# Queries and keys projected transposed and rotated from the accumulators, attention by pairs of key steps with expert and output work between them

## The chip, the cores and the metric

The kernel runs on the 8 cores of one Trainium2 chip, each core on its own two of 16 sequences, with no traffic between cores. A core has TensorE (PE, matmuls from SBUF into the accumulators, PSUM), VectorE (DVE), ScalarE (ACT), GpSimd (POOL) and SyncE (SP), which here only issues DMAs. Each engine works through its own instructions in program order and waits on semaphores. The metric is the device time of the slowest core in microseconds; less is better.

## What is computed

Per core: T = 4096 tokens (two sequences of 2048), width 1024, 16 heads of 64, causal attention, and a gate that sends each token to 2 of 8 experts. Cut to what matters:

```python
xn = layernorm(x)                                  # float16
Q, K, V = xn @ qw, xn @ kw, xn @ vw                # 16 heads of 64
Q, K = rope(Q), rope(K)                            # pairs (2i, 2i+1) turned by the position
score = Q @ K.T / 32, causal mask, softmax
s = softmax(score) @ V, merged @ ow
logits = xn @ Wg.T;  vals, sel = top_k(logits, 2);  w = softmax(vals)
y = w0 * (xn @ We[sel0].T + be[sel0]) + w1 * (xn @ We[sel1].T + be[sel1])
out = x + s * silu(y)
```

## The kernel before, in words

All instructions are written out by Python loops; `W(engine, fn, waits, inc)` appends one to the list of its engine, so the order of an engine is the order in which the code emits. DMAs go out on SyncE's queue (`dma("sync", ...)`) or GpSimd's.

**Layer norm, gate, routing** (lines 340 to 610). 32 tiles of 128 tokens are normed, stored to `xn_sp`, and turned by TensorE into `xnT` (L413). Then 768 small matmuls give the gate logits (L454), and a chain of VectorE instructions gives the top two experts, and for every token and choice its row in a list sorted by expert (`pos1i`, `pos2i`); the list is cut into NSLOT = 71 tiles of 128 rows, each of one expert.

**Projection** (lines 616 to 757), by token tile: 48 matmuls give queries, keys and values with tokens on partitions (L668). ScalarE copies them out (L674 to L682), VectorE rotates the queries (L701 to L715), GpSimd the keys (L726 to L742), with cosine and sine tiles that are loaded for each token tile. Results go to `q_sp`, `k_sp`, `v_sp`. In each tile the normed rows are also loaded again and scattered to their places in `xs_sp` by two indirect DMAs (L629), on GpSimd's queue. A barrier ends the stage.

**Attention** (L1006 to L1097), for 16 head pairs `hu`, four query groups `qg` of 512 and key steps `kc` of 128: 640 steps, of which 256 lie on the diagonal and are narrower. `score` makes two matmuls (L1014), one per head, against keys from `kz`, where the other head's 64 rows are zero; ScalarE takes the exponential of both (L1025); on a diagonal step GpSimd multiplies with the mask (L1032); `pv`, two steps later, makes two matmuls with the values (L1050). At a unit's end `tail_a` and `tail_b` divide by the sums and store to `at_sp`. `kz` is filled from a transposed load of the keys by two VectorE copies (`split_k`, L795).

**Expert and output work** are whole tiles in the list `fills`, run between attention steps from step 160 on, a quarter of a tile per step: `moe_tile` (16 matmuls with the weights `wcol` of the tile's expert, L848, two copies, L866, a store to `y_sp`), then `g_tile` (bias matmuls, L913, gathered rows of `y_sp` weighted, L923 and L928, SiLU, L936), then `o_tile` (16 matmuls with `ow`, L977, and the product with the gate). The second sequence's 16 `o_tile`s follow after attention. The 16 expert-weight columns `wcol` (converted from float32 by the DMA, on GpSimd's queue) are loaded after the projection, since SBUF is full before; `load_xs` loads four tiles of rows in eight transposing DMAs.

## Time and profile before

| | us |
|---|---|
| median of 3 runs | 2272.1 (2267.92 to 2289.02) |
| the profiled execution, slowest core (4) | 2264.4 |
| spans of the eight cores in it | 2194.8 to 2264.4 |

| engine | busy us | share of the span | instructions |
|---|---|---|---|
| TensorE | 1473.5 | 65% | 6890 |
| VectorE | 891.5 | 39% | 1333 |
| ScalarE | 921.9 | 41% | 1387 |
| GpSimd | 686.6 | 30% | 711 |

The shares are means over stages with different limits, so the rows below give the stages apart. Matmuls are pipelined: a busy TensorE in the table is not one at its peak, and the time from the start of one matmul to the start of the next tells more than a matmul's own duration. The chain of work that ended last passes through TensorE for 33% of the span, VectorE 21%, "issue" (time in which an engine waited for nothing that the profile shows) 15%, ScalarE 12%, DMA 11%.

### The profile page before, as it was taken

The page shows a single profiled execution, that of the slowest core. Times are in us where ns is not written, and L with a number is a line of the kernel's source. Part 1 is how long each engine was busy: PE and PEld are TensorE (multiplying, and loading weights), DVE is VectorE, ACT ScalarE, POOL GpSimd, SP SyncE. Part 2 cuts the span into 40 slices and gives each one's busy share as a digit, 9 for nine tenths or more (in the row PEclk, how much of TensorE's full clock was granted, in tenths as well). Part 3 has the DMA queues.
Part 4 walks back from the last instruction along what each step waited for, and adds up shares of the span by engine and source line. Part 5 has one row for each costly group of instructions (what it writes and reads, how often), then busy time and mean ns, then how long its engine had stood idle before and what let it go on. Part 6 is the DMA issues. An engine that isn't in the chain of part 4 may idle for free.

```text
span 2264.4 us, 24779 instructions; the slowest of 8 cores (2194.8 to 2264.4 us)
## 1 busy us (share of the span) xinstructions
PE 1473.5 (65%) x6890; PEld 609.3 (27%) x6890; DVE 891.5 (39%) x1333; ACT 921.9 (41%) x1387; POOL 686.6 (30%) x711
## 2 busy tenths in 40 slices
PE   0222618777787770007778898999889577665769
PEld 0111503323233220002223343333333122211224
DVE  1666264556555552001222323332323355454216
ACT  0655112121212120007887454555555445465860
POOL 1100015777777776002211111110110423232210
PEclk9999999889888885558999999999999698776889
DMA  5322013333434347992114535534652856353116
GB/s 169 97 85 75 25 38 103 136 141 123 154 130 146 125 152 125 129 144 60 46 45 115 143 118 142 138 103 135 151 142 87 283 194 188 130 176 119 45 47 242
DMA packets 252016, 280.06 MB, mean 124 GB/s; under 512 B 154640, under 2 KB 187408, under 8 KB 251872
## 3 DMA queue, kind: packets, MB, share of 16 engines
q1 hardware_dynamic: 210976, 178.04, 27.8%
q0 software_dynamic: 40912, 100.43, 16.8%
q8 instruction: 65, 1.06, 0.2%
q14 instruction: 63, 0.52, 0.1%
HBM read 138.90 MB, written 120.91 MB: 115 GB/s over the span
## 4 chain that ended last, share of the span: by engine, by line
PE 33%; DVE 21%; issue 15%; ACT 12%; DMA 11%; SPq 5%; POOL 4%; DVEq 1%; ACTq 0%; POOLq 0%
PE PC L848 11%; ACT AR L1025 8%; DMA AR<-c_sin 7%; PE PV L1050 7%; PE PC L977 5%; PE PA L1014 4%; PE PB L1014 3%; SPq L277 3%; DVE AR L705 3%; DVE AR L707 3%; DVE AR L715 2%; DVE AR L709 2%; SPq L276 2%; POOL AR L1032 2%; DVE m L344 2%
## 5 line engine op out<-in xcount | busy, mean ns | idle before, releaser
L1050 PE MATMUL PV<-AR 128*128 128x512 f16 (+3 forms) x1280 | 363.0, 368 | 214.3 <-POOL AR L1032 164.4
L1025 ACT ACTIVATE AR<-PA 128x1024 f16<-128x1024 f32 x320 | 299.8, 937 | 375.1 <-PE PA L1014 370.8
L1032 POOL TENSOR_TENSOR AR<-AR,tri 128x256 f16<-128x256 f16 x256 | 179.5, 712 | 792.9 <-ACT AR L1025 785.3
L1025 ACT ACTIVATE AR<-PB 128x1024 f16<-128x1024 f32 (+1 forms) x320 | 271.8, 849 | 221.7 <-PE PB L1014 202.8
L848 PE MATMUL PC<-wcol,AR 128*128 x1136 | 269.7, 392 | 20.9 <-DVE AR L866 10.4
L1014 PE MATMUL PA<-AR 128*128 128x512 f16 (+1 forms) x640 | 191.1, 382 | 135.0 <-DMA AR<-q_sp 52.3
L668 PE MATMUL PA<-AR 128*128 128x512 f16 x512 | 194.1, 467 | 103.9 <-ACT AR L682 103.2
L866 DVE COPY AR<-PC 128x512 f32<-128x512 f32 x142 | 97.3, 691 | 340.0 <-PE PC L848 263.8
L1050 PEld LDWEIGHTS PV<-AR 128*128 128x128 f16 x1280 | 119.2, 101 | 376.7 <-issue 283.4
L668 PE MATMUL PC<-AR 128*128 128x512 f16 x512 | 211.7, 413 | 0.0
L1014 PE MATMUL PB<-AR 128*128 128x512 f16 (+2 forms) x640 | 175.0, 357 | 10.3 <-ACT AR L1025 10.3
L1074 DVE COPY AR<-PV 64x512 f32<-64x512 f32 x64 | 43.6, 681 | 308.6 <-PE PV L1050 308.4
L848 PEld LDWEIGHTS PC<-wcol,AR 128*128 128x128 f16 x1136 | 113.5, 101 | 160.7 <-issue 52.3
L668 PE MATMUL PB<-AR 128*128 128x512 f16 x512 | 156.2, 385 | 0.0
L413 PE MATMUL PC<-idn,AR 128*128 128x128 f16 x256 | 54.3, 264 | 136.1 <-DVE AR L424 102.8
L977 PE MATMUL PC<-AR 128*128 128x512 f16 x512 | 124.4, 405 | 22.5 <-DMA AR<-at_sp 15.5
L1014 PEld LDWEIGHTS PA<-AR 128*128 128x128 f16 x640 | 50.2, 100 | 246.7 <-issue 226.7
L674 ACT CAST AR<-PA 128x512 f16<-128x512 f32 x32 | 18.8, 586 | 230.6 <-PE PC L668 83.7
L701 DVE TENSOR_TENSOR AR<-AR 128x512 f32<-128x512 f16 x32 | 22.2, 693 | 220.7 <-DMA AR<-c_sin 206.2
L668 PEld LDWEIGHTS PA<-AR 128*128 128x128 f16 x512 | 55.2, 112 | 198.1 <-issue 162.1
L682 ACT CAST AR<-PC 128x512 f16<-128x512 f32 x64 | 38.5, 601 | 164.4 <-DMA v_sp<-AR 164.4
L923 DVE SCALAR_TENSOR_TENSOR AR<-AR,w,PC 128x512 f32<-128x512 f32 x64 | 45.0, 744 | 106.7 <-PE PC L913 51.2
(139 smaller groups left out, 1899.9 us busy)
## 6 DMA issues: line engine op xcount, KB each, us to landing
y_sp<-AR SPq DMA_DIRECT2D x71, 512.0 KB, 3.0
wcol<-we POOLq DMA_DIRECT2D x16, 1024.0 KB, 84.5
...
```

What stands on the lines that cost most here:

```text
L277: return e.dma_start(out, in_)
L413: W("tensor", lambda e, q=q, c=c, bp=bp: e.transpose(tp16[bp][:, :], xn16[q][:, c * 128:(c + 1) * 128], idn[:, :]), waits=[("eV", tok[("xc ...
L668: e.matmul(o_, lhs, rhs, start=(c == 0), stop=(c == NCH - 1)),
L705: W("vector", lambda e, se_=se_, sn_=sn_: e.tensor_mul(rh(rt[1][:, :]), se_[:, :, 1, :], sn_), inc="eV")
L707: W("vector", lambda e, se_=se_, sn_=sn_: e.tensor_mul(rh(rt[2][:, :]), se_[:, :, 0, :], sn_), inc="eV")
L848: mi = e.matmul(PG[:, :], xb[:, c * 512 + ti * 128: c * 512 + (ti + 1) * 128], wcol[2 * c + half][:, bass.ds(cur["v"], 512)], start=(c == ...
L866: W("vector", lambda e, b=b, half=half, PG=PG: e.tensor_copy(ysb[b][:, half * 512:(half + 1) * 512], PG[:, :]), waits=[("eT", mm), ("sys%d ...
L977: e.matmul(PCs[half][:, :], aT[b][:, c * 512 + ti * 128: c * 512 + (ti + 1) * 128], owS[:, c * D + half * 512: c * D + (half + 1) * 512], ...
L1014: qg=qg: e.matmul(PS[:, 512 * p2 + w0:512 * p2 + 512], kz[p2][:, kc * 128:(kc + 1) * 128], qT[b][:, qg * 512 + w0:(qg + 1) * 512], start=T ...
L1025: W("scalar", lambda e, PS=PS, sb=sb, w0=w0: e.activation(vw_(expb[sb], w0, 512), vw_(PS, w0, 512), AF.Exp, scale=SC), waits=[("eT", C["eT ...
L1032: W("gpsimd", lambda e, sb=sb, w0=w0: e.tensor_mul(vw_(expb[sb], w0, w0 + 128), vw_(expb[sb], w0, w0 + 128), tri[:, :].unsqueeze(1).broadc ...
L1050: last=last: e.matmul(PV2[:, 512 * p2 + w0:512 * p2 + 512], vS[b][:, kc * VP + p2 * 64:kc * VP + p2 * 64 + 128], expb[sb][:, 512 * p2 + w0 ...
```

## The change

The kernel is rewritten from the input to the end of attention; the arithmetic of the result stays.

* Tokens go in groups of four tiles. Layer norm (`stats`, `small`, `norm`, with the mean and variance instructions of VectorE), turning (`turn`) and gate (`gate`) of the next group stand between the projections of this group; there is no barrier.
* `pair` projects queries or keys transposed: head dimension on partitions, even and odd elements of four heads apart, 512 tokens in the free dimension. VectorE multiplies the accumulators with resident cosines and sines (two products of 1024), GpSimd adds and subtracts the halves; the result is stored as it is loaded later. Attention loads it with plain DMAs (`load_kq`), without `kz` and `split_k`.
* All of `xs_sp` is zeroed by nine DMAs on SyncE's queue during the projection. The scatters follow once the routing is known, in the last group. The expert weights come as 16 contiguous pieces: six during the projection, six after the first 16 scatter tiles, four after the last.
* Scores are two matmuls of 64 rows on the two halves of the array. Attention goes by pairs of key steps, with four exponent buffers; the mask product moves from GpSimd to VectorE.
* Expert, gate and output tiles are generators that yield after four matmuls; from pair 45 on, 1.25 us worth per pair run, partly ahead of the pair's value matmuls. Each group's rows come by one transposing DMA. The output order is changed, and the last eight gate tiles stand in the tail.

The core of the diff (old and new code of the main functions; "..." where lines are left out):

```diff
-                        rhss = [qv[:, hs, :, :], kv[:, hs, :, :],
-                                vwS[:, c * D + 512 * grp:
-                                    c * D + 512 * grp + 512]]
...
+        def pair(g, j, which):
...
+            for ab in range(2):
+                for c in range(NCH):
+                    o = j * 2048 + c * 256 + ab * 128
+                    W("tensor", lambda e, o=o, ab=ab, c=c: e.matmul(
+                        PS[:, ab * 512:ab * 512 + 512],
+                        wS[:, o:o + 128], xb[:, c * 512:c * 512 + 512],
+                        start=(c == 0), stop=(c == NCH - 1)),
+                      waits=ws, inc="eT")
...
+            W("vector", lambda e: e.tensor_tensor(
+                v3(rt1[tb]), P3, bc2(cs), op=ALU.mult),
+              waits=[("eT", C["eT"]), ("scs", 32)] + fre, inc="eV")
+            W("vector", lambda e: e.tensor_tensor(
+                v3(rt2[tb]), P3, bc2(sn), op=ALU.mult), inc="eV")
...
+            on_v = g == NG - 1 and j >= 2
+            eng, sem = ("vector", "eV") if on_v else ("gpsimd", "eP")
...
+            W(eng, lambda e: e.tensor_sub(
+                rst[r][:, 0:512], rt1[tb][:, 0:512], rt2[tb][:, 512:1024]),
+              waits=ws, inc=sem)
...
+        for g in range(NG):
+            for ti in range(GT):
+                nt_ = (g + 1) * GT + ti
+                if nt_ < NT:
+                    norm(nt_)
+                if g + 2 < NG:
+                    stats((g + 2) * GT + ti)
...
+                pair(g, ti, 0)
+                if g == NG - 1:
+                    run_route(14)
+                pair(g, ti, 1)
+                if nt_ < NT:
+                    turn(nt_)
...
+                vhalf(g, ti, 0)
+                if nt_ < NT:
+                    gate(nt_)
+                vhalf(g, ti, 1)
...
+        load_v(1)
+        scatter(10)
+        for x in range(6, 12):
+            w_load(x, "swl", [("eT", tok["p1_t"])])
+        scatter(1000)
...
+        for x in range(12, 16):
+            w_load(x, "swl", scat + [("eV", tok["p1_v"]),
+                                     ("eT", C["eT"]), ("eA", tok["wmT"])])
...
-                      kz[p2][:, kc * 128:(kc + 1) * 128],
-                      qT[b][:, qg * 512 + w0:(qg + 1) * 512],
+                      kT[b][64 * p2:64 * p2 + 64,
+                            kc * 128:(kc + 1) * 128],
+                      qT[b][64 * p2:64 * p2 + 64,
+                            qg * 512 + w0:(qg + 1) * 512],
...
-                W("gpsimd", lambda e, sb=sb, w0=w0: e.tensor_mul(
+                W("vector", lambda e, sb=sb, w0=w0: e.tensor_mul(
...
-            for c in range(NCH):
-                dma("sync", xsT[b][:, c * 512:c * 512 + n],
-                    xs_sp[r0:r0 + n, c * 128:(c + 1) * 128],
-                    "sxs%d" % b, transpose=True, waits=ws)
-                ws = ()
+            dma("sync", xsT[b].rearrange("k (c q) -> k c q", c=NCH)[:, :, 0:n],
+                xs_sp[r0:r0 + n, :], "sxs%d" % b, transpose=True, waits=ws)
...
-            if i > 0:
-                moe_store(i - 1)
+                    moe_store(i)
...
+        for m in range(NP + 1):
+            if m == 26:
                 load_xs(0)
                 load_xs(1)
...
+                scores(2 * m, hu, qg, kc)
+                st0 = C["eT"]
+                scores(2 * m + 1, hu, qg, kc + 1)
+                st1 = C["eT"]
+                expo(2 * m, hu, qg, kc, st0)
+                expo(2 * m + 1, hu, qg, kc + 1, st1)
...
+            if m >= MOE_FROM:
+                owed += RATE
+                owed = fill(owed * 0.5) + owed * 0.5
+            if m >= 1:
+                pu, phu, pqg, pkc = pairs[m - 1]
+                pv(2 * m - 2, phu, pqg, pkc)
+                pv(2 * m - 1, phu, pqg, pkc + 1)
...
+            if m >= MOE_FROM:
+                owed = fill(owed)
```

The order of VectorE in the projection. Before, one token tile (AR is the SBUF arena that holds nearly all tiles; the four products and two sums are the rotation of the queries):

```order
L701 TENSOR_TENSOR AR<-AR 128x512
L705 TENSOR_TENSOR AR<-AR 128x512
L707 TENSOR_TENSOR AR<-AR 128x512
L709 TENSOR_TENSOR AR<-AR 128x512
L712 TENSOR_TENSOR AR<-AR 128x16x32
L715 TENSOR_TENSOR AR<-AR 128x16x32
```

After, one quarter of a group (PA and PB are accumulators):

```order
L402 TENSOR_SCALAR AR<-AR,rc_0 128x1024
L358 BN_STATS bns<-AR 128x6 x2
L362 BN_AGGR mv<-bns 128x2
L489 TENSOR_TENSOR AR<-PA,AR 128x1024
L492 TENSOR_TENSOR AR<-PA,AR 128x1024
L489 TENSOR_TENSOR AR<-PB,AR 128x1024
L492 TENSOR_TENSOR AR<-PB,AR 128x1024
```

The norm and statistics of later tiles moved between the rotations, and the rotation's products read the accumulators; its sums are on GpSimd.

GpSimd at the end of the projection, before (wcol are the expert weights, tri is the mask):

```order
L277 DMA k_sp<-AR 128x1024
L277 DMA v_sp<-AR 128x8x192
L771 MEMSET AR 64x2048
L773 MEMSET AR 64x2048
L277 DMA wcol_43<-we 128x8x512
...
L277 DMA wcol_58<-we 128x8x512
L1032 TENSOR_TENSOR AR<-AR,tri 128x2x128 x180
```

After, from the 15th scatter tile on:

```order
L726 DMA xs_sp<-AR,pos1i 9088x1024
L726 DMA xs_sp<-AR,pos2i 9088x1024
L282 DMA wcol_49<-we 128x4096
L282 DMA wcol_50<-we 128x4096
L282 DMA wcol_51<-we 128x4096
L282 DMA wcol_52<-we 128x4096
L282 DMA wcol_53<-we 128x4096
L282 DMA wcol_54<-we 128x4096
L282 DMA AR<-xn_sp 128x1024
L726 DMA xs_sp<-AR,pos1i 9088x1024
L726 DMA xs_sp<-AR,pos2i 9088x1024
```

The mask products are gone from behind the weight loads, and scatters stand before and behind them.

TensorE between attention and expert work, before (PV is the accumulator of the values, PC those of expert and output work):

```order
L1014 MATMUL PA<-AR 128x512 x2
L1050 MATMUL PV<-AR 128x256 x2
L1014 MATMUL PB<-AR 128x512 x2
L1050 MATMUL PV<-AR 128x128 x2
L844 TENSOR_LOAD eidx
L848 REGISTER_ALU x2
L848 MATMUL PC<-wcol_43,AR 128x512
L848 REGISTER_ALU
L848 MATMUL PC<-wcol_45,AR 128x512
L848 REGISTER_ALU
```

After:

```order
L1066 MATMUL PA<-AR 128x512 x2
L1066 MATMUL PB<-AR 128x512 x2
L879 REGISTER_ALU
L879 MATMUL PC<-wcol_51,AR 128x512
L879 REGISTER_ALU
L879 MATMUL PC<-wcol_53,AR 128x512
L879 REGISTER_ALU
L879 MATMUL PC<-wcol_55,AR 128x512
L879 REGISTER_ALU
L879 MATMUL PC<-wcol_57,AR 128x512
L1114 MATMUL PV<-AR 128x256 x2
L1114 MATMUL PV<-AR 128x128 x2
```

Where a whole tile of 16 matmuls stood behind four steps, four of its matmuls now stand between the scores of a pair and the value matmuls of the pair before.

## Rows read from the trace of the kernel before

**Rows 1.** Stretches: start:end, length, busy us (instructions) of PE, PEld, DVE, ACT, POOL; clock, DMA share, GB/s

```profile
0.00:362.00 362.00, 111.40 (x1156) 64.91 (x1157) 177.82 (x586) 122.89 (x322) 37.02 (x58) 1.00 0.25 80
362.00:874.00 512.00, 376.64 (x1463) 149.93 (x1461) 291.04 (x191) 96.87 (x186) 383.49 (x316) 0.86 0.41 137
874.00:1021.00 147.00, 2.24 (x6) 0.57 (x6) 1.62 (x2) 2.32 (x3) 18.04 (x19) 0.50 1.14 132
1021.00:1197.00 176.00, 133.06 (x582) 50.11 (x582) 36.70 (x51) 145.44 (x190) 40.46 (x60) 0.91 0.21 48
1197.00:1752.00 555.00, 499.28 (x2288) 212.55 (x2288) 164.16 (x240) 295.73 (x377) 80.29 (x116) 0.97 0.47 130
1752.00:2090.00 338.00, 219.09 (x810) 78.03 (x810) 157.21 (x187) 175.54 (x203) 103.51 (x109) 0.77 0.57 183
```

**Rows 2.** Timeline of the projection's last tile: start us, duration us, engine, line, instruction

```profile
858.60 3.23 DVE L709 TENSOR_TENSOR AR<-AR 128x512 f32<-128x512 f16 x1
858.97 1.19 POOL L726 TENSOR_TENSOR AR<-AR 128x512 f32<-128x512 f16 x1
860.09 1.18 POOL L730 TENSOR_TENSOR AR<-AR 128x512 f32<-128x512 f16 x1
...
866.22 1.26 POOL L742 TENSOR_TENSOR AR<-AR 128x512 f16<-128x512 f32 x1
```

**Rows 3.** Groups of instructions: count, busy us, mean ns, idle before with its releasers

```profile
L701 DVE TENSOR_TENSOR AR<-AR 128x512 f32<-128x512 f16 x32 | 22.2, 693 | 220.7 <-DMA AR<-c_sin 206.2 <-ACT AR L682 14.4
L994 DVE TENSOR_TENSOR AR<-AR 128x1024 f32<-128x1024 f32 x32 | 39.8, 1244 | 5.9 <-DVE AR L988 5.9
L344 DVE TENSOR_REDUCE m<-AR 128x1 f32<-128x1024 f16 x32 | 39.0, 1220 | 3.3
L1032 POOL TENSOR_TENSOR AR<-AR,tri 128x256 f16<-128x256 f16 x256 | 179.5, 712 | 792.9 <-ACT AR L1025 785.3
```

**Rows 4.** Chain that ended last, in order of time: start us, length us, what

```profile
247.20 26.39 PE PC L454 x768
...
878.04 13.45 POOL wcol L277 x15
...
1235.19 3.45 PE PC L848 x16
```

**Rows 5.** Waits from 874 to 1030 us: who waited for whom; us in total, times, longest

```profile
POOL wcol L277 <- issue: 128.5, 1, 128.5
...
PE PV L1050 <- POOL AR L1032: 124.9, 1, 124.9
```

**Rows 6.** Timeline of the start: the first VectorE work on loaded data

```profile
36.83 0.68 DVE L308 CAST AR<-AR 8x1024 f16<-8x1024 f32 x1 [35.49 <-DMA AR<-wg]
```

**Rows 7.** Groups of instructions that issue DMAs on GpSimd's queue

```profile
L629 POOL DMA_INDIRECT xs_sp<-AR,pos2i x32 | 34.5, 1078 | 9.8 <-issue 8.6 <-DMA AR<-c_sin 1.2
L629 POOL DMA_INDIRECT xs_sp<-AR,pos1i x32 | 32.8, 1025 | 102.1 <-DMA AR<-xn_sp 100.2 <-issue 1.9
...
L277 POOL DMA_DIRECT2D AR<-x_c x32 | 17.7, 553 | 182.3 <-ACT AR L358 182.3
```

**Rows 8.** Groups of instructions: the bias matmul of eight rows

```profile
L913 PE MATMUL PC<-be16s,AR 8*128 8x512 f16 x64 | 27.1, 489 | 28.4 <-DVE AR L923 20.1 <-DMA AR<-wmT_sp 7.4
```

**Rows 9.** Waits from 1200 to 1760 us: VectorE's copies of expert results

```profile
DVE AR L866 <- DMA y_sp<-AR: 59.4, 9, 10.9
```

**Rows 10.** Timeline of SyncE's queue: one group's transposing loads

```profile
1300.35 10.25 SPq L276 DMA_TRANSPOSE AR<-xs_sp  x8
```

**Rows 11.** Timeline of the turn to the output work: VectorE's first gather

```profile
1778.43 1.41 DVE L923 SCALAR_TENSOR_TENSOR AR<-AR,w,PC 128x512 f32<-128x512 f32 x2 [15.90 <-DMA AR<-y_sp,pos2i]
```

**Rows 12.** Timeline of the tail: its first output matmuls

```profile
2201.83 4.54 PE L977 MATMUL PC<-AR 128*128 128x512 f16 x13 [12.12 <-DMA AR<-at_sp]
```

**Rows 13.** The stretch 1500:1600 on cores 2 and 3, the busiest and idlest TensorE; columns of rows 1

```profile
1500.00:1600.00 100.00, 93.37 (x433) 40.13 (x433) 30.09 (x44) 53.98 (x68) 11.81 (x18) 0.98 0.48 135
1500.00:1600.00 100.00, 86.61 (x401) 37.10 (x400) 29.53 (x43) 50.57 (x66) 15.50 (x22) 0.95 0.55 141
```

1232 lines of the change are left out of this document (616 added, 616 removed).

## The prediction

> **What bounds the kernel now.** I read the busy time by stretch first, then the chain and the waits inside each stretch. No engine bounds the whole span; each stretch has its own bound [rows 1]. Up to 362 us the layer norm, gate and routing run with TensorE 31% busy. From 362 to 874 the projection runs: TensorE 377 of 512 us, at a mean granted clock of 0.86 (0.5 is its level of 1.2 GHz, 1.0 that of 2.4). From 874 to 1021 every compute engine stands. From 1021 to 1197 attention runs alone, ScalarE busiest with 145 of 176 us. From 1197 to 1752 attention and expert tiles share TensorE, 499 of 555 us. Then the output work runs with TensorE 65% busy.
>
> In the projection the reader should see that TensorE is not the bound. VectorE rotates the queries and GpSimd the keys, both from SBUF to SBUF; a product that takes 0.69 us alone [rows 3] takes 3.23 us while two GpSimd products of 1.18 us run [rows 2]. The cosine and sine tiles are fetched anew for each of 32 tiles, and VectorE waits 206.2 us in all for them [rows 3]. So 48 matmuls that need 48 x 0.216 = 10.4 us (16 in 3.45 us, [rows 4]) get 512 / 32 = 16 us. In the standing stretch the causal-mask product sits on GpSimd behind the 16th expert-weight load, whose issue is held for 128.5 us; TensorE waits 124.9 us for that mask [rows 5].
>
> **The change part by part.** *Head.* Before, the first real VectorE work waits until 36.8 us for the gate weights, queued behind 6 MB [rows 6]. Now the input tiles go first. A fetch of 5 us, four tiles of statistics (each two half-reductions of about 0.61, from the 1.22 of [rows 3]), and four turns through ScalarE, VectorE and TensorE of some 4.3 us make 31 us, an estimate; I take 36, with 25 and 37 [rows 6] as ends.
>
> *Layer norm and projection together.* The norm of group g+1 is laid between the projections of group g, so the first 362 us no longer stand in front. Per tile TensorE has 48 matmuls (10.35 us), eight transposes at a quarter of 0.216 (0.43) and eight gate matmuls at 0.034 (0.27; 768 in 26.39 us, [rows 4]); with handovers I take 11.4 us. What hides the others: VectorE makes four rotation products of 1024 columns straight from the accumulators at some 1.24 us (nearest row of that width, [rows 3]), statistics 1.4, norm 0.5, small work 0.3: 7.2 us. GpSimd makes four sums at 1.26 [rows 2]: 5.0 us. The per-tile fetch of cosines and the transposing loads of queries and keys go. New are zero stores of 18.6 MB on SyncE's queue and six weight loads; with them some 85 MB move in 383 us, 222 GB/s where the projection now moves 137 at a DMA share of 0.41 [rows 1], so about 0.66: hidden. 32 x 11.4 = 365. In the last group the routing chain (about 78 small VectorE instructions, 26 us by estimate) joins 16 products (20 us) and eight sums (5.5): 51 us, and TensorE waits twice for it, 15 us. A cold start costs 3. End of projection: 36 + 383 = 419.
>
> *Start of the expert work.* The mask product goes to VectorE, so weight loads on GpSimd's queue no longer stop attention. It costs VectorE at most the 0.71 us of GpSimd [rows 3], 16 per head pair, 11 of some 50 us; copies of expert accumulators queue behind it, and the second accumulator half covers 1.7 us of that. But the 64 scatters, which ran inside the projection, now come after the routing, with ten weight loads among them. A scatter tile costs 1.03 + 1.08 us of issue, its fetch 0.55 [rows 7], with gaps 3.2. The positions are known about 28 us before 419, so 16 tiles are through at 419 + 23. Six weight loads follow. Their rate: 16, first issued at 878 [rows 4], the last at 1020 [rows 5], so 9 us each; the new ones are one run per partition, I take 8, from 6 to 9.5. They end near 419 + 72. The fetches of the last 12 tiles queue behind them: 419 + 115. The last four loads overwrite tables that are in use until then: 419 + 147 (130 to 165). Attention reaches pair 45, where the first expert tile stands, at 419 + 5 + 45 x 2.1 = 419 + 100 and then waits with everything, since TensorE runs in order. SyncE's queue holds two transposing loads that wait for the scatters too, with attention stores behind them; these come free before the weights. So the expert work starts at 419 + 147 = 566, against 1197.
>
> The 2.1 us: attention alone took 156 steps in 176 us, 2.26 per two steps, with ScalarE busy 145.4, 1.86 per two [rows 1]. Scores a pair ahead and four exponent buffers should close most of that gap.
>
> *Attention with fills.* Expert, gate and output tiles are cut into pieces of four matmuls, 1.25 us per pair: 71 x 3.48 + 24 x 0.45 + 16 x 3.48 = 313.6 us, so 251 pairs, up to pair 296 of 320. TensorE per pair: a head pair (20 pairs) has 24 full steps and 16 diagonal ones of 0.625 on average, so products with V take 68 x 0.216 / 20 = 0.73 us. Scores took the same; now each is a 64-row matmul on its own half of the array. One after the other they still cost 0.73; run together, 0.37. No row shows two half-array matmuls. The nearest, an 8-row matmul, is no shorter than a full one [rows 8], but nothing excludes overlap; I take the middle, 0.55. Sum: 0.55 + 0.73 + 1.25 = 2.53 us, above ScalarE's 1.86: TensorE bounds.
>
> The page TensorEngine Tiling (Array Packing) of the Trainium skill, section Tiling Modes, says that different row tiles execute in parallel, but that a change of tiling mode drains the engine, which happens twice per pair here. By the first statement alone the total would be about 1375; the trace of before shows neither.
>
> How much is lost: before, a tile with its four steps needs 3.45 + 4 x 136 / 40 x 0.216 = 6.39 us and got 555 / 71 = 7.8, of which 59.4 / 71 = 0.84 were waits for the store of expert results [rows 9], held behind eight transposing loads of 10.25 us on SyncE [rows 10]. Those stores now go out ahead of the transposes, so I count that wait as gone: 6.39 / 6.96 = 0.92. 2.53 / 0.92 = 2.75; 251 x 2.75 = 690 (639 to 740 at the ends of the score price).
>
> *Turn to the output work.* Before, VectorE waits 15.9 us for the first gather [rows 11]; the new order has eight gate tiles first, in two batches: 25. *Rest of attention:* 24 pairs x 2.1 = 50. *Tail:* before, 75 us from the last product with V at 2189.7 to the end, 12.1 of them for a fetch [rows 12]; eight gate tiles (3.5) and one gather batch behind its SiLU (9) come in: 87.
>
> Sum against the profiled execution of 2264.4: 36 + 383 + 147 + 690 + 25 + 50 + 87 = 1418. The median of the runs is 7.7 above that execution: 1426.
>
> **The rivals.** *Scores overlap fully.* For it: separate partitions and separate accumulator banks. Against: no row. 690 becomes 639: 1375.
>
> *Rotation still the bound.* VectorE and GpSimd nearly exclude each other where both read two SBUF operands [rows 2]. The new products have one operand in the accumulators; if they exclude all the same, a tile needs 7.2 + 5.0 to 6.0: 26 to 58 us more, 1452 to 1484.
>
> *Lower clock under denser work.* If the clock stays at the projection's 0.86 [rows 1] instead of 1.00 in the new projection and 0.97 later, 365 becomes 424 and 690 becomes 778: 1573. Against it: in the densest stretch, with TensorE 87 to 93% busy on all eight cores, the clock was 0.95 to 0.98 [rows 13]. The page TensorE: Matmul & The Clock Gate of the Trainium skill, Part 1, tells of a current limiter that takes a die to 13/16 of the clock when several of its cores run dense matmuls. By that figure the sum would be an estimated 1645; [rows 13] do not show it.
>
> *Slower than before.* The eight transposing loads of a group (10.25 us, [rows 10]) become one instruction over all 1024 columns. If it is much slower, 18 of them bound the expert stretch: it decides once one takes over (690 + 846) / 18 = 85 us. That would need the single instruction to lose the parallel work of all eight, 8 x 10.25 = 82 us, and a little more: 2272 to 2300. Against it: the same bytes in the same tiles.
>
> **How the numbers follow.** Forecast, 1380 to 1450: 0.45. Full overlap, 1320 to 1380: 0.23. Rotation bound: 0.12. Lower clock: 0.10. Weights or gathers later still, to 1570: 0.08. Slower: 0.02. The range 1320 to 1570 leaves out some 0.15. Within 1% is about what a measurement of this kernel cannot tell from no change. Faster by over 1%: 0.97; within 1%: 0.01; slower: 0.02.
>
> **What would show it.** Right: a projection of 11.4 us per tile, TensorE over 90% busy, ending near 420; TensorE standing some 45 us before 566 for the last weight loads; 2.75 us per pair after that; no mask on GpSimd. Wrong: VectorE products over 1.5 us beside GpSimd; a clock under 0.9 in dense stretches; transposing loads over 30 us, or copies waiting for the expert store; expert work starting after 600. Two scores of a step taking 0.22 or 0.43 us settle their price.

## The result, and the profile after

The changed kernel takes 1635.8 us in the median of 4 runs (1619.21 to 1670.8) beside 2270.0 for the kernel before. Two of its four runs are longer because single cores fell behind; the ratio of the other two to those of before is 0.717, with a 95% interval of 0.711 to 0.723. The forecast was 1426, its range 1320 to 1570: the direction was right, but the time lies outside the range. The profiled execution took 1617.5 us, 199 more than the sum of 1418 that was made for it. Lined up stretch by stretch:

| stretch | forecast us | measured us, core 7 | miss |
|---|---|---|---|
| start to the first projection matmul | 36 | 46 | +10 |
| projection, with routing, to the first score | 383 | 392 | +9 |
| to the first expert matmul | 147 | 162 | +15 |
| expert stretch | 544 (198 pairs of 2.75) | 561 | +17 |
| output stretch, to the last score | 221 (53 pairs of 2.75, 25, 50) | 344 | +123 |
| tail | 87 | 112 | +25 |

The same boundaries as stretches of the trace (columns as in [rows 1]):

```profile
0.00:46.00 46.00, 5.16 (x56) 3.99 (x56) 9.41 (x26) 9.71 (x10) 3.08 (x8) 1.00 0.90 277
46.00:357.00 311.00, 309.72 (x1798) 149.88 (x1799) 190.30 (x267) 91.43 (x119) 140.96 (x117) 1.00 0.75 201
357.00:438.00 81.00, 48.34 (x208) 21.10 (x208) 49.64 (x87) 7.49 (x12) 41.24 (x44) 0.79 0.61 181
438.00:600.00 162.00, 78.87 (x360) 24.63 (x360) 29.61 (x65) 90.42 (x119) 59.32 (x72) 0.73 0.92 223
600.00:1161.00 561.00, 518.93 (x2708) 203.08 (x2708) 218.31 (x416) 394.21 (x511) 0.00 (x0) 1.00 0.49 138
1161.00:1505.00 344.00, 229.73 (x920) 72.90 (x919) 150.09 (x223) 193.80 (x234) 58.95 (x60) 0.76 0.50 163
1505.00:1617.50 112.50, 69.85 (x287) 28.07 (x285) 65.32 (x79) 12.75 (x16) 8.47 (x8) 0.88 0.53 179
```

In the projection TensorE is busy throughout at a clock of 1.00, where [rows 1] had 377 of 512 us at 0.86. The two stretches that carry attention and dense work differ: TensorE is 93% busy at 1.00 with expert tiles, 67% at 0.76 with gate and output tiles. Output work beside attention took 338 us before [rows 1] and takes 344 now, but the two hold different shares of the work. From the last expert matmul to the end it is a fairer comparison: 507 us before with 99 pairs of key steps left (the last expert matmul starts at 1757), 456 now with 77 left. The 22 pairs fewer, at attention's own 2.26 us of before, are worth 50 us: here the change gained nothing else, and the tail, 75 us before, takes 112 with eight gate tiles in it.

The turn into the output stretch, TensorE's timeline (start us, us, instruction, idle before it and what ended that):

```profile
1161.48 0.38 PE L1066 MATMUL PB<-AR 64*128 64x512 f16 x2
1175.35 1.01 PE L955 MATMUL PC<-AR 8*128 8x512 f16 x2 [13.49 <-DMA AR<-be]
...
1208.10 1.24 PE L955 MATMUL PC<-AR 8*128 8x512 f16 x2 [12.70 <-DVE AR L967]
```

VectorE's and ScalarE's timelines of the same place:

```profile
1207.21 1.41 DVE L967 SCALAR_TENSOR_TENSOR AR<-AR,w,PC 128x512 f32<-128x512 f32 x2 [2.44 <-DMA AR<-y_sp,pos2i]
...
1196.14 1.28 ACT L980 ACT_TABLE_LOAD   x1 [15.07 <-DVE AR L972]
1197.44 3.89 ACT L980 ACTIVATE AR<-AR 128x1024 f16<-128x1024 f32 x4
1201.35 1.28 ACT L1082 ACT_TABLE_LOAD   x1
```

And GpSimd's:

```profile
1199.31 0.99 POOL L942 DMA_INDIRECT AR<-y_sp,pos1i  x1 [21.51 <-ACT AR L980]
```

TensorE stands 13.49 us for the bias rows (L955 is the gate tile's bias matmul), then 12.70 for VectorE's weighted sum (L967), which stands behind masks that wait for the exponentials, and last for a gather. ScalarE stands 15.07 us in front of the SiLUs (L980), because they are next in its order and their inputs are late; attention's exponentials (L1082) are behind them. The next gathers go out only after these SiLUs.

### The profile page after: what moved, and what is told of

It reads as the page before. It is cut to its first block, busy times and chain, and to the rows that moved or that the text cites. A ratio compares the mean times of both kernels' runs of the same rounds, so it can differ in the third digit from the quotient of the medians.

```text
span 1617.5 us, 21494 instructions; the slowest of 8 cores (1600.6 to 1617.5 us)
## 1 busy us (share of the span) xinstructions
PE 1260.6 (78%) x6330; PEld 503.7 (31%) x6330; DVE 712.7 (44%) x1162; ACT 799.8 (49%) x1017; POOL 312.0 (19%) x308
## 3 DMA queue, kind: packets, MB, share of 16 engines
q10 hardware_dynamic: 1760, 4.29, 0.9%
## 4 chain that ended last, share of the span: by engine, by line
PE 57%; ACT 11%; DMA 10%; issue 9%; DVE 7%; POOL 4%; SPq 2%; DVEq 0%; ACTq 0%; POOLq 0%
PE PC L879 13%; PE PV L1114 11%; ACT AR L1082 8%; PE PC L1020 7%; PE PB L472 6%; PE PV L523 6%; PE PA L472 6%; DMA xs_sp<-AR,pos2i 4%; PE PA L1066 4%; PE PB L1066 3%; POOL xs_sp L726 2%; SPq L281 2%; DMA AR<-y_sp,pos2i 2%; DVE AR L967 2%; DMA xn_sp<-AR 2%
## 5 line engine op out<-in xcount | busy, mean ns | idle before, releaser
L1082 ACT ACTIVATE AR<-PA 128x1024 f16<-128x1024 f32 x320 | 299.3, 935 | 286.7 <-PE PA L1066 195.1
L1114 PE MATMUL PV<-AR 128*128 128x512 f16 (+3 forms) x1280 | 316.1, 373 | 62.4 <-ACT AR L1082 38.7
L1082 ACT ACTIVATE AR<-PB 128x1024 f16<-128x1024 f32 (+1 forms) x320 | 271.9, 850 | 1.2 <-PE PA L1066 1.2
L1096 DVE TENSOR_TENSOR AR<-AR,tri 128x256 f16<-128x256 f16 x256 | 73.2, 292 | 282.9 <-ACT AR L1082 237.7
L1066 PE MATMUL PA<-AR 64*128 64x512 f16 (+1 forms) x640 | 125.1, 386 | 70.9 <-ACT AR L1082 46.3
L1020 PE MATMUL PC<-AR 128*128 128x512 f16 x512 | 145.6, 432 | 43.6 <-DVE AR L967 33.3
L1066 PE MATMUL PB<-AR 64*128 64x512 f16 (+2 forms) x640 | 117.3, 359 | 41.8 <-ACT AR L1082 36.2
L501 POOL TENSOR_TENSOR AR<-AR 128x512 f16<-128x512 f32 x60 | 76.4, 1274 | 244.2 <-DVE AR L492 244.2
L523 PE MATMUL PV<-AR 128*128 128x512 f16 x512 | 120.2, 379 | 0.0
L472 PE MATMUL PA<-AR 128*128 128x512 f16 x512 | 117.5, 383 | 0.0
L1020 PEld LDWEIGHTS PC<-AR 128*128 128x128 f16 x512 | 50.0, 107 | 122.4 <-issue 85.7
L1152 DVE TENSOR_TENSOR AR<-AR 128x512 f16<-128x512 f32 x64 | 44.3, 692 | 89.9 <-ACT AR L1133 46.2
```

Source lines behind the costliest of these rows:

```text
L472: W("tensor", lambda e, o=o, ab=ab, c=c: e.matmul(PS[:, ab * 512:ab * 512 + 512], wS[:, o:o + 128], xb[:, c * 512:c * 512 + 512], start=(c ...
L501: W(eng, lambda e: e.tensor_sub(rst[r][:, 0:512], rt1[tb][:, 0:512], rt2[tb][:, 512:1024]), waits=ws, inc=sem)
L523: W("tensor", lambda e, c=c: e.matmul(PV2[:, 512 * half:512 * half + 512], xb[:, c * 512 + ti * 128:c * 512 + ti * 128 + 128], vwS[:, c * ...
L1020: e.matmul(PCs[half][:, :], aT[b][:, c * 512 + ti * 128: c * 512 + (ti + 1) * 128], owS[:, c * D + half * 512: c * D + (half + 1) * 512], ...
L1066: qg=qg: e.matmul(PS[:, 512 * p2 + w0:512 * p2 + 512], kT[b][64 * p2:64 * p2 + 64, kc * 128:(kc + 1) * 128], qT[b][64 * p2:64 * p2 + 64, q ...
L1082: W("scalar", lambda e, PS=PS, sb=sb, w0=w0: e.activation(vw_(expb[sb], w0, 512), vw_(PS, w0, 512), AF.Exp, scale=SC), waits=[("eT", st), ...
```

## Experiments

All runs but *best* and *best3* load the sorted rows as rows and leave their transposition out, so that the experts multiply wrongly placed numbers; *plain* is the base, and every other edit is made on it. The table gives, as medians over the eight cores, the start of the first score and of the first expert matmul, the lengths of the three last stretches (first to last expert matmul, on to the last score, on to the end) and the span, each worked out from the first and last row of those matmuls on every core, and at the end the span of the slowest core. Of the kernels that ran more than once the fastest run was profiled; the others took up to 125 us longer.

| run | score | expert | expert stretch | output stretch | tail | span | slowest |
|---|---|---|---|---|---|---|---|
| changed kernel | 434 | 604 | 561 | 331 | 114 | 1611 | 1618 |
| plain | 434 | 598 | 561 | 331 | 115 | 1603 | 1616 |
| start2 | 434 | 595 | 562 | 317 | 118 | 1593 | 1622 |
| head_order | 422 | 587 | 561 | 332 | 114 | 1595 | 1637 |
| w_late | 434 | 592 | 561 | 334 | 116 | 1604 | 1618 |
| hold | 442 | 637 | 561 | 332 | 114 | 1647 | 1658 |
| mask_pool | 441 | 663 | 556 | 340 | 116 | 1674 | 1691 |
| same_rows_c | 435 | 599 | 598 | 359 | 114 | 1673 | 1681 |
| no_gate | 442 | 605 | 561 | 218 | 79 | 1466 | 1486 |
| out_late_c | 435 | 599 | 561 | 186 | 285 | 1632 | 1643 |
| g_spread_c | 435 | 600 | 561 | 311 | 114 | 1588 | 1597 |
| turn_wait_c | 434 | 598 | 561 | 315 | 117 | 1592 | 1603 |
| ring8 | 437 | 606 | 561 | 330 | 106 | 1600 | 1641 |
| silu_exp | 445 | 606 | 561 | 317 | 111 | 1597 | 1609 |
| no_bias | 450 | 618 | 561 | 316 | 104 | 1596 | 1631 |
| out2 | 433 | 599 | 529 | 349 | 78 | 1555 | 1565 |
| comb2 | 424 | 582 | 519 | 356 | 77 | 1536 | 1668 |
| best | 421 | 581 | 565 | 355 | 77 | 1579 | 1687 |
| best3 | 444 | 604 | 565 | 356 | 85 | 1611 | 1626 |

In the last six kernels made (hold, mask_pool, silu_exp, no_gate, no_bias, best3) the cores of one die, and in some others a single core, begin attention 10 to 90 us after the rest, which moves the span; so lengths of stretches are compared. In one run the expert stretch repeats from core to core within 3 us, the output stretch within 6 to 30.

### The start of the expert work

**plain.**

```diff
-            dma("sync", xsT[b].rearrange("k (c q) -> k c q", c=NCH)[:, :, 0:n],
-                xs_sp[r0:r0 + n, :], "sxs%d" % b, transpose=True, waits=ws)
+            dma("sync", xsT[b].rearrange("k (t d) -> k t d", d=D)
+                [:, 0:n // 128, :], xs_sp[r0:r0 + n, :].rearrange(
+                    "(t k) d -> k t d", k=128), "sxs%d" % b, waits=ws)
```

> The changed kernel with the sorted rows loaded as rows instead of transposed, in the same bytes, places and waits (the transposition is left out, so the experts multiply wrongly placed numbers; the kernel without it is the base of the runs that follow). Theory: in the changed kernel the two transposing loads held SyncE's queue for 34 us (555 to 590 us) while TensorE did 0.7 us in 20; as rows they land in 10 us or less, the experts begin 20 to 30 us earlier: 1585 to 1600 us. Rival: the last 4 MB of expert columns, issued at the same time, land as late as the transposes did, and the start stays: 1608 to 1625 us.

Measured: 1617.35 us, the first expert matmul at 598 where the changed kernel has 604. The theory falls. SyncE's queue in the changed kernel (timeline):

```profile
506.07 4.97 SPq L282 DMA_DIRECT2D at_sp<-AR  x2
555.17 34.26 SPq L281 DMA_TRANSPOSE AR<-xs_sp  x2
589.54 0.98 SPq L282 DMA_DIRECT2D at_sp<-AR  x2
```

The chain of work that ended last, in the base (core 1):

```profile
504.07 47.59 issue
551.68 2.44 issue
555.94 36.71 DMA at_sp<-AR
```

The stores of finished head pairs (`at_sp`) stand behind the loads, which wait for the scatters until 555 us. Plain loads leave the queue at once, but the store behind them still needs 36.71 us to land, with the 16 DMA engines in use all the time (a share of 0.94 on core 1 from 555 to 592). Transposing was not what was slow.

**start2.** `m == 26` becomes `m == 44`, and `MOE_FROM = 45` becomes 52.

> Base: the changed kernel with plain loads (transposition of the sorted rows left out; 1617 us). The two loads of sorted rows are issued at pair 44 instead of 26, and expert work begins at pair 52 instead of 45. Theory: in the base attention stands from 548 to 595 us because the stores of finished head pairs stand in SyncE's queue behind these loads, which wait for the scatters until 555 us; issued later they hold nothing, 52 pairs instead of 45 are done when expert work begins at about 595 us, and the 7 pairs at 2.0 to 2.4 us give 12 to 18 us: 1599 to 1605 us. Rival: the 16 DMA engines are full until 595 us (share 1.0), the stores land as late as before whatever stands ahead of them, and the stop stays: 1610 to 1625 us.

Seven cores ended at 1573 to 1598 us, one at 1622.5 whose first score came some 20 us late. Expert and output stretch together take 879 us instead of 892, since seven pairs more are done before: 10 us by the median span, a little under the theory's 12 to 18. What ends the wait now is another transfer. Waits of core 0, 430 to 640 us:

```profile
PE PC L880 <- DMA wcol<-we: 21.6, 1, 21.6
```

TensorE stands 21.6 us for the last expert columns, until 594.6.

**w_late.** The loop of `w_load(x, ...)` for 6 to 11 goes behind `scatter(1000)`.

> Base: the changed kernel with plain loads (transposition of the sorted rows left out; 1617 us). Six of the sixteen 1 MB expert columns (6 to 11) are issued after the scatters instead of among them. Theory: the scatters stood 39 us (473 to 513 us) because their buffers come free only behind the 6 MB; without them the scatters end by 515 to 525 us and the sorted rows can be loaded then, but all 10 MB of columns now come after them at about 250 GB/s, 40 us: expert work begins at 575 to 590 us, 5 to 15 us earlier, and no store of the projection has to pass the 6 MB: 1600 to 1612 us. Rival: the bytes between 400 and 590 us alone set the start, at a DMA share of 1.0: within 6 us of 1617.

The rival: 592 instead of 598, the same span. **hold.** `scatter(6)` goes, `scatter(10)` becomes `scatter(16)`, and:

```diff
+                if gt == 0:
+                    scw = scw + [(s_, C[s_]) for s_ in (
+                        "sq0", "sq1", "sk0", "sk1", "sv0", "sv1")]
```

> Base: the changed kernel with plain loads (transposition of the sorted rows left out; 1617 us). No scatter is issued before the last stores of the projection have landed; the six expert columns follow after the first 16 scatter tiles as before. Theory: attention's first exponential waits 9 to 16 us on every core, and in several of the runs above 47 to 67 us on one or two cores (which then set the time), for the last store of values, because GpSimd's scatters fill the DMA engines ahead of it; with the scatters held the wait is 6 us or less on all eight cores, the scatters themselves end about as late (553 to 575 us) since bytes bound them: 1600 to 1617 us, all cores within 25 us of one another. Rival: the scatters' 20 us of later start come out one for one at the start of the expert work: 1630 to 1645 us.

1659.58 and 1672.73 us in two runs, over both ranges. The first exponential waits 4.8 to 8.4 us for the value store instead of 9 to 15, close to the theory; but GpSimd's first scatter waits 37 to 40 us for the same store, and the expert work begins 39 us later, 30 on the die whose cores are in time, more than the rival's 20. Read with *w_late* and *plain*, this points to a start that is set by when the scatters can begin and by the bytes that must move before 600 us, and less by the order among them; of that order only the two changes here were tried.

**mask_pool.**

```diff
-                W("vector", lambda e, sb=sb, w0=w0: e.tensor_mul(
+                W("gpsimd", lambda e, sb=sb, w0=w0: e.tensor_mul(
```

> Base: the changed kernel with plain loads (transposition of the sorted rows left out; 1617 us). The mask product back on GpSimd, one part of the change undone. Theory (in-order VectorE): in the output stretch the mask stands in VectorE's order behind products of 1.2 to 1.4 us of gate and output work, and the value matmuls behind it; on GpSimd, which is idle but for gathers, 10 to 25 us go: 1592 to 1607 us. Rival: GpSimd needs 0.71 us for what VectorE does in 0.29, and waits behind the gathers' issues: the same or up to 20 us more, 1614 to 1637 us.

1693.7 us in the median of three runs, over both ranges. The median core starts expert work at 663, 65 us later; on the four cores that begin attention in time it is 651 to 658, 57 us later. Waits of one of these, 430 to 652 us:

```profile
PE PV L1115 <- POOL AR L1097: 101.7, 3, 101.2
```

This is [rows 5] again, 101 us for 125: attention waits for a mask behind scatters and loads in GpSimd's order. The output stretch does not gain (335 to 342): masks on GpSimd are no better there than in VectorE's order. What they cost in the one and in the other is not told apart.

**head_order.** The loads of the second to fourth block of `qw` and `kw`, and of `c_rt`, move behind the first four `norm(t)`.

> Base: the changed kernel with plain loads (transposition of the sorted rows left out; 1617 us). The loads of query and key weights of the second to fourth column block are issued after the first four stores of the normed rows instead of ahead of them. Theory: the first projection matmul stood until 46 us because the first store of normed rows went behind 4 MB of weights (issued at 17, VectorE freed at 43 us) and the fourth tile needs its buffer; with the stores first it begins at 29 to 33 us: 1601 to 1606 us. Rival: then the later weights come too late, and the projection stops at them for as long: 1613 to 1621 us.

The theory: the first projection matmul comes at 32 instead of 45 us, the expert work 11 us earlier, the median span 8 us lower. But core 1 ended at 1636.6, as its first score came 25 us or more after the others'.

### The price of the scores

**same_rows_c.**

```diff
-                      kT[b][64 * p2:64 * p2 + 64,
+                      kT[b][0:64,
                             kc * 128:(kc + 1) * 128],
-                      qT[b][64 * p2:64 * p2 + 64,
+                      qT[b][0:64,
```

> Base: the changed kernel with plain loads (transposition of the sorted rows left out). Besides, both heads of a head pair read keys and queries from rows 0 to 63, so that both score matmuls of a step sit in the same half of the array (the second head of each pair is computed with the first head's keys: its part of the result is left out too). Theory: the two 64-row matmuls of a step run beside one another when they sit in different halves (in the changed kernel step follows step 0.22 us apart); in one half they run one after the other, 0.43 us a step. 198 pairs of steps in the stretch bound by TensorE give 2 x 198 x 0.21 = 83 us more, the rest of the 640 steps up to 50 more: 80 to 130 us over the base. Rival: the halves buy nothing, only the latency is seen: within 10 us of the base.

1682.8 us, 65 more, under the theory's 80 to 130. Timeline of TensorE in the expert stretch of the changed kernel:

```profile
904.58 0.39 PE L1066 MATMUL PA<-AR 64*128 64x512 f16 x2
904.81 0.38 PE L1066 MATMUL PB<-AR 64*128 64x512 f16 x2
905.12 1.04 PE L879 MATMUL PC<-wcol,AR 128*128 x4
```

The same with both heads in one half:

```profile
898.79 0.60 PE L1067 MATMUL PA<-AR 64*128 64x512 f16 x2
899.23 0.59 PE L1067 MATMUL PB<-AR 64*128 64x512 f16 x2
899.75 1.04 PE L880 MATMUL PC<-wcol,AR 128*128 x4
```

Start to start, a pair of full steps takes 0.23 + 0.31 = 0.54 us in two halves and 0.44 + 0.52 = 0.96 in one, as most such pairs do: the two heads do run beside one another. The expert stretch grew by 37 us only (598 for 561), not 83: TensorE's busy time in it went from 519 to 586 us, 67 more, so that 30 us of the extra work went into what had been idle.

### The output stretch

**no_gate.** `g_tile` keeps its `yield` alone, and `o_tile` multiplies with `xt` instead of `gst`.

> Base: the changed kernel with plain loads (transposition of the sorted rows left out; 1617 us). All gate tiles are left out (gathers, bias matmuls, weighted sums, SiLU); the output product takes the input tile in the gate's place. Theory: the output stretch missed its forecast of 221 us (349 measured) because of the gate tiles; without them 53 pairs with output tiles at 2.8 us and 24 alone at 2.3 to 2.5 us give 203 to 210 us, and the tail 10 to 25 us less: 1617 - 150 to 170 = 1447 to 1470 us. Rival: output tiles between pairs stop the engines by themselves (one set of value accumulators, copies and products in VectorE's order, half clock): the stretch stays over 260 us, 1520 us or more.

The theory, with 8 us more in the stretch than its 203 to 210: 218 us instead of 331, and a tail of 79 instead of 115. Stretches of core 5 of this kernel (expert, output, tail):

```profile
591.00:1152.00 561.00, 518.42 (x2706) 203.19 (x2707) 217.97 (x416) 394.39 (x511) 0.00 (x0) 1.00 0.42 137
1152.00:1368.00 216.00, 175.16 (x880) 63.28 (x878) 88.82 (x153) 155.11 (x199) 2.03 (x4) 0.92 0.38 123
1368.00:1445.00 77.00, 60.05 (x266) 26.22 (x266) 43.44 (x54) 2.68 (x5) 0.00 (x0) 0.91 0.60 207
```

Core 5 of the base, output and tail:

```profile
1160.00:1492.00 332.00, 223.32 (x928) 71.70 (x925) 151.18 (x225) 194.94 (x236) 59.15 (x60) 0.77 0.51 171
1492.00:1607.00 115.00, 72.48 (x282) 28.47 (x280) 64.98 (x78) 11.65 (x14) 8.46 (x8) 0.84 0.52 175
```

Without gate tiles the clock is 0.92 instead of 0.77. A gate tile thus costs 113 / 24 = 4.7 us in the stretch and 36 / 8 = 4.5 in the tail, where the forecast counted 0.45 us and two latencies.

**out_late_c.** All `g_tile` and `o_tile` go behind the last pair.

> Base: the changed kernel with plain loads (transposition of the sorted rows left out; 1617 us). All gate and output tiles come after attention, only expert tiles lie between its pairs. Theory: as it stands the output work costs more between the pairs than behind them: 77 pairs alone at ScalarE's 2.3 to 2.6 us (two exponentials of 0.93 us and its share of the end of a query group) take 177 to 200 us, the 32 output tiles behind them at the 4.2 us of the last stretch 135 us and 30 to 40 us to start: 1162 + 345 to 375 = 1510 to 1540 us. Rival: the pairs hide most of the output work even now, and moving it out costs what it hides: over 1640 us.

1645.3 us, the rival. Attention alone took 186 us, 2.42 per pair, as expected for this run (the prediction had 2.1); but the output work behind it took 285, 8.9 us per token tile, not 4.2. Between the pairs output work and attention take 331 + 115 = 446, one after the other 471: laying them together hides 25 us.

Four edits each take away one wait.

**g_spread_c.** `yield 0.45` at the end of `g_tile` becomes `yield 1.25`.

> Base: the changed kernel with plain loads (transposition of the sorted rows left out). A gate tile counts 1.25 units of fill instead of 0.45, so that one comes per pair of key steps and not two or three. Theory (held accumulators): in the output stretch VectorE needs 2.7 us for each gate tile, and with two in a row TensorE's next work in order stands behind the accumulators that they hold (46 us of waits on the two products); spread out, these waits and the half clock behind them go: 35 to 60 us under the base. Rival (SiLU batches with two table loads, and the half clock by itself): these stay, 12 us or less under the base.

20 us in the stretch (311), 15 by the span, between the two. **turn_wait_c.** `yield 0.0` in `g_begin` becomes `yield 15.0`.

> Base: the changed kernel with plain loads (transposition of the sorted rows left out). After the loads and gathers that open the output stretch are issued, 12 pairs of key steps of attention come before the first gate tile. Theory: TensorE stands 17 to 40 us there (11.9 us busy of 40) because the first gate tile's matmul stands in its queue ahead of attention that is ready, and waits for a load that came behind the last expert stores; with attention first, 20 to 35 us go under the base. Rival: attention alone is bound by ScalarE at the same pace at which it stood, and the pairs are missing later as cover: within 8 us of the base.

16 us in the stretch, 11 by the span: less than the theory, more than the rival. **ring8.** `y1b` and `y2b` get eight buffers in place of four, and `g_gather` runs eight tiles ahead.

> Base: the changed kernel with plain loads (transposition of the sorted rows left out; 1617 us). Eight buffers for each of the two gathered rows of a token tile instead of four, so that gathers go out eight tiles ahead. Theory (gate chain): with four buffers the gathers of a group of four tiles (8 issues of 1.25 us on GpSimd and 9 us to land) begin only after the SiLUs of the group before, which come after its products on VectorE (4 x 2.7 us) and after attention's exponentials in ScalarE's order; alone, behind attention, eight groups took 287 us, 36 us each. With eight buffers the gathers leave this round: 4 x 12 us or more of the six groups in the output stretch, 40 to 70 us under the base, 1547 to 1577 us. Rival (accumulators held by VectorE, table loads, half clock): the gathers land before they are used as it is; within 12 us of 1617.

Nothing in the stretch, 9 us in the tail: the rival. More room for gathers is not what the stretch lacks. (Two cores began attention some 25 us late and ended at 1635 and 1641.) **silu_exp.** `AF.Silu` becomes `AF.Exp`.

> Base: the changed kernel with plain loads (transposition of the sorted rows left out; 1617 us). The exponential in the place of SiLU (SiLU itself is left out), so that ScalarE keeps its table. Theory: each of the eight SiLU batches costs two table loads of 1.28 us in ScalarE's order, 6 of them between exponentials that TensorE waits for (43 us of such waits in the output stretch): 10 to 18 us less, and with them half-clock time behind the stops: 1597 to 1608 us. Rival: these waits overlap with those of the other engines: within 5 us of 1617.

14 us by the median, 306 to 333 by core where the base has 328 to 338. The four cores with 306 to 313 are those that began attention late; the others have 321 to 334. It leans to the theory, but how much of the 14 us the table loads are stays open.

**no_bias.** The bias matmuls of `g_tile` go, and the first sum reads `y2b[r][:, hs_]` where `PCs[half]` stood.

> Base: the changed kernel with plain loads (transposition of the sorted rows left out; 1617 us). The gate tiles' bias matmuls are left out, their first weighted sum reads the second gathered row in the accumulators' place; gathers, the same three products on VectorE and the SiLUs stay. Gate tiles as a whole cost about 146 us (116 in the output stretch, 30 in the tail). Theory (accumulators): most of it is TensorE standing in order behind the two accumulators that a gate tile takes and that VectorE frees late, and the half clock after it; without the bias matmuls 60 to 110 us go: 1507 to 1557 us. Rival (VectorE's and ScalarE's own time in order: 4.0 us and 1.6 us per gate tile ahead of copies, masks and exponentials that attention waits for): 35 us or less, 1582 us or more.

15 us in the stretch, 11 in the tail: the rival. Waits at the accumulators gave way to others. Waits of core 4, 1140 to 1480 us:

```profile
PE PA L1056 <- ACT AR L1072: 68.9, 19, 12.6
ACT L970 <- DVE AR L962: 57.3, 6, 24.9
```

ScalarE stands 57 us in front of SiLUs (L970) whose sums are not there yet, and TensorE 69 us for the exponentials behind them; in the changed kernel, from 1160 to 1510, these are 39 and 34.

**out2.** One gate tile per pair, `yield 1.25` ahead of each SiLU batch, `yield 8.0` at the turn, the last eight gate tiles in `fills`, `RATE = 1.35`.

> Base: the changed kernel with plain loads (transposition of the sorted rows left out; 1617 us). Four edits of the output work in one: one gate tile per pair (1.25 units), the four SiLUs of a group one unit later than the products they read, 8 units of attention alone after the gathers are issued, and the last eight gate tiles between the pairs instead of in the tail; the fill's rate 1.35 instead of 1.25. Theory: the output stretch and the tail are long (348 + 107 us) because engines that work in order wait for one another at the gate tiles; the edits take these waits away one by one, together with the half clock that follows them: 60 to 95 us under the base, 1522 to 1557 us. Rival: what remains is the pace of ScalarE with its SiLU batches and TensorE's half clock, and the sum is no more than the 19 and 13 us that the first and the third edit gave alone: 1580 to 1600 us.

1566.84 us, 50 under the base, between the two. The tail is 37 us shorter. The rate moves the border between the other stretches; together they take 878 instead of 892 us, with 32 gate tiles in place of 24. By the 779 us of *no_gate* that is 3.1 us per gate tile instead of 4.7.

### All together

**comb2**, on the base, and **best**, which leaves nothing out: rows are loaded by tile and turned on TensorE.

> Base: the changed kernel with plain loads (transposition of the sorted rows left out; 1617 us). All edits in one: the order of the loads at the head, the expert columns after the scatters, the sorted rows loaded at pair 44 and expert work from pair 52, eight gather buffers, one gate tile per pair, the SiLUs one unit later, 8 units of attention at the turn, the last gate tiles between the pairs, fill rate 1.4. If the stops are independent their gains add: 15 (head) + 15 (start) + 51 (the four output edits measured together) + 20 to 40 (gathers): 1495 to 1515 us. Rival: behind these stops stands TensorE's half clock or ScalarE's pace, and what one edit gives the other takes: 1540 to 1565 us.

> The same edits on a kernel that leaves nothing out: the sorted rows are loaded tile by tile and transposed on TensorE (8 transposes per tile, into the accumulator between the tile's two halves, and a copy on VectorE). Each tile costs TensorE 0.45 to 1.0 us more, 32 to 71 us for 71 tiles, of which the stretch's idle 7% (40 us) takes a part: 10 to 50 us over the kernel with plain loads and all edits: 1510 to 1560 us, under the changed kernel's 1619 us in any case. Rival: the copies hold the accumulator that the next tile waits for, another 1 us per tile: 1600 us or more.

comb2: seven cores between 1525 and 1586 us, median 1536, close to the rival's 1540; but core 3 took 1667.5, and so the time lies over both ranges. best: seven between 1569 and 1596, core 1 1687.0; 1688.65 to 1719.03 us in three runs, over its forecast too. The fill rates differ (1.4 and 1.52), so expert and output stretch are taken together: 920 instead of 875, so that the transposes cost 45 us, 0.63 per tile. The late core decides both runs profiled. Core 3 of comb2, TensorE at the end of the projection:

```profile
430.05 0.59 PE L468 MATMUL PB<-AR 128*128 128x512 f16 x1 [1.18 <-issue]
434.33 0.59 PE L468 MATMUL PB<-AR 128*128 128x512 f16 x1 [3.69 <-issue]
436.91 0.59 PE L468 MATMUL PB<-AR 128*128 128x512 f16 x1 [1.99 <-issue]
```

and its longest wait for a DMA from 360 to 700 us:

```profile
ACT AR L1086 <- DMA v_sp<-AR: 67.1, 1, 67.1
```

Matmuls with nothing to wait for come up to 3.7 us apart while GpSimd issues scatters, the last at 495 us, and the first score is 82 us behind the median core's. Then the projection's last store, issued at 506.8, lands at 570.6, among ten expert columns that were issued from 503 to 508 and land from 514 to 572. The edit puts the columns behind the scatters, so the late store meets all ten; in *head_order*'s late core, with the columns in their old places, the longest such wait is 50 us. Core 1 of best shows the same two things, with the same 67 us. That instructions arrive late in the first is a reading of "issue", not shown. All three kernels with the head's new order had such a core, and at least two without it.

**best3.** As best, without the head's and the columns' new order, with the last sum of `o_tile` on GpSimd.

> A kernel that leaves nothing out: sorted rows loaded tile by tile and transposed on TensorE, eight gather buffers, one gate tile per pair, SiLUs one unit later, 8 units of attention at the turn, the last gate tiles between the pairs, sorted rows loaded at pair 44 and expert work from pair 52; the order of the loads at the head and of the expert columns is the changed kernel's. New: the last sum of an output tile (1.22 us on VectorE, 32 of them) on GpSimd. If a gate tile's price is the time of VectorE's work in its order (rival of the run without bias matmuls, which gave 15 of 113 us), taking 1.22 us per output tile from VectorE shortens the stretch from the last expert matmul to the last score from the 355 us of the kernel before it to 335 to 345, and the tail from 77 to 65 to 72 us; expert work begins at 595, its stretch takes 565: 1560 to 1585 us. If VectorE's time is not it, the stretch stays at 355 and the tail at 77: 1590 to 1600 us. Over 1620 us, on one core, where its first score comes 20 us or more after the others'.

The rival for the stretch: it stays at 356, and the tail grows to 85. The time is 1630.65 us in the median of 6 runs, in each of which the cores of one die were some 20 us behind; on the other die the profiled cores end at 1594 to 1605, those of the changed kernel at 1601 to 1617. Whether it is faster is open. Groups from 1160 to 1530 us of core 5:

```profile
L1067 POOL TENSOR_TENSOR AR<-AR 128x1024 f32<-128x1024 f32 x17 | 36.1, 2126 | 170.9 <-DVE AR L1056 166.7 <-DVE AR L1119 4.1
...
L1119 DVE TENSOR_TENSOR AR<-AR,tri 128x256 f16<-128x256 f16 x68 | 26.4, 409 | 61.7 <-ACT AR L1105 59.2 <-issue 2.2
...
L1175 DVE TENSOR_TENSOR AR<-AR 128x512 f16<-128x512 f32 x17 | 15.3, 898 | 30.2 <-DMA at_sp<-AR 13.8 <-ACT AR L1156 9.8 <-ACT AR L1153 4.7
```

A sum of 1.22 us on VectorE takes 2.13 on GpSimd, and beside it VectorE's mask product goes from 288 to 409 ns, its closing product from 696 to 898 (*best*, same core and window). Of the 21 us that left VectorE here, 12 came back. No kernel that leaves nothing out was shown to beat the changed one.

## Why the prediction was right or wrong

**Head (36).** Low by 10. The row of the timeline that I did not foresee:

```profile
43.26 0.49 DVE L402 TENSOR_SCALAR AR<-AR,rc 128x1024 f16<-128x1024 f16 x1 [18.28 <-DMA xn_sp<-AR]
```

The fourth tile needs the buffer of the first, whose store stands in SyncE's queue behind 4 MB of weights. My estimate counted the compute chain and not the queue past which a store must go; *head_order* shows it. (The terms that I listed for 31 us add up to 27.)

**Projection (11.4 per tile).** Right, slightly high: 11.0, by TensorE alone at a clock of 1.00, the sum of its matmuls without handovers. From the chain of work that ended last, the queries of two column blocks, one tile's worth of work apart:

```profile
335.77 3.45 PE PA L472 x16
...
346.77 3.45 PE PA L472 x16
```

The rival of a rotation that stays the bound falls. Single lines of the rotation (count, least, median and most ns, first and last start), VectorE's product and GpSimd's sum:

```profile
L489 DVE TENSOR_TENSOR AR<-PA,AR x32: 1223/1224/1226, 57.7 to 430.2; 128x1024 f32<-128x1024 f32 x32
...
L501 POOL TENSOR_TENSOR AR<-AR x60: 1255/1267/1477, 60.2 to 398.7; 128x512 f16<-128x512 f32 x60
```

VectorE's products with one operand in the accumulators take 1.22 us at all times beside GpSimd's sums, where [rows 2] had 3.23 for 0.69. Lower clock under denser work did not come on core 7: 1.00 with TensorE busy throughout. The Trainium skill (TensorE: Matmul & The Clock Gate, Part 1) tells of a limiter at 13/16 with several dense cores on a die. Core 7 does not show it, though all four cores of each die are dense; other cores do, in spells. Core 4 of the changed kernel in its tail, core 1 of *best3* in the projection and core 1 of the kernel before in its projection (columns as in [rows 1], the clock third from the end):

```profile
1577.00:1614.00 37.00, 34.33 (x131) 14.03 (x129) 22.79 (x26) 0.93 (x1) 0.00 (x0) 0.81 0.52 177
...
97.00:105.00 8.00, 8.00 (x38) 3.67 (x37) 6.05 (x8) 1.01 (x1) 2.50 (x2) 0.81 0.70 209
...
696.00:722.00 26.00, 21.78 (x83) 8.50 (x82) 12.06 (x10) 4.90 (x10) 20.43 (x18) 0.81 0.56 171
```

So [rows 13] were too narrow a place to look. In *best3* such spells leave core 1 a mean of 0.93 from 46 to 350 us, where core 5 has 1.00, and that die begins attention some 20 us late. In the changed kernel's profile only cores 4 and 5 have them, under 50 us in the tail: the miss is not theirs. What sets them off stays open. TensorE waited for the routing 10.4 and 18.5 us in the last group, 29 where I counted 15.

**Start of the expert work (566).** 34 late, of which 19 come from the head and the routing. The mask step was right, and *mask_pool* prices it at 57 us. What ended the wait was half wrong. The last weights land 160 us after the first score (434.8 and 594.6, *start2*, core 0), 13 more than the 147; but in the changed kernel attention itself, ahead of the expert tile in TensorE's order, stands until 594 behind head-pair stores, which stand behind loads that wait for scatters and then in a crowd of transfers. I had said that these would come free before the weights.

**Pairs with expert tiles (2.75 us).** 561 / 198 = 2.83, right within 3%, with some luck. Scores came out at 0.54 us for full widths, 0.46 at the mean width of 0.85, between my middle (0.55) and full overlap (0.37). A pair then needs 0.46 + 0.73 + 1.25 = 2.44 us, 0.86 of what it got and not 0.92: a price too high and a loss too small made up for one another. The Trainium skill (TensorEngine Tiling (Array Packing), Tiling Modes) says both that row tiles run in parallel and that a change of mode drains the engine; the trace agrees with both: 0.23 from step to step, 0.31 to the next work. The store of expert results no longer holds VectorE's copies ([rows 9], 59.4 us); from 600 to 1161 they wait for TensorE:

```profile
DVE AR L900 <- PE PC L879: 159.6, 64, 4.6
```

**Single transposing load.** The rival of a slower kernel falls: in the expert stretch one load takes 4.7 to 6.4 us of SyncE's queue, half of the eight in [rows 10]. Only the first, at 555 us in the crowd of transfers, took 29.

**Turn, rest of attention, tail (221 + 87).** Here the sum broke: +148 of 199. The failing step is "24 x 0.45": gate tiles entered the fill by TensorE's share alone, with one latency of 25 at the turn and, in the tail, 3.5 and 9. Without them the sum's own terms give 191 us (44.5 pairs of 2.75, 33 of 2.1) and a tail of 74.5, so I had counted 42 us for all 32 gate tiles. *no_gate* shows 113 and 36, 149 in all: 107 us of the 148. The rest was low by 27 and 4: 49 pairs with output tiles took 2.85 us each, 25 pairs alone 2.23, and the 4 pairs at the turn 22 us, with a wait for the loaded results of attention (core 5):

```profile
1173.50 1.87 PE L983 MATMUL PC<-AR 128*128 128x512 f16 x4 [11.67 <-DMA AR<-at_sp]
```

That the 218 us without gate tiles lie so close to the 221 forecast with them is chance. The last 10 us are core 7's own: its output stretch is the longest of the eight. I never asked what a gate tile does on the other engines: 2.7 us on VectorE and 1.7 on ScalarE with its table loads, placed in the orders that attention's copies, masks and exponentials also go through. Of the 113 us some 34 lie at the turn, 66 among the output tiles and 13 in the 25 pairs behind the last of these (*plain* against *no_gate*). Single edits showed 20 (two in a row), 16 (the turn), 14 (table loads), 15 (accumulators) and 0 (gathers); they need not add, and after the four edits of *out2* 3.1 us per gate tile are left. What those are made of, and how much of them is the lower clock (0.77 with them, 0.92 without), stays open.
